# Attention's output turned by transposing transfers instead of TensorE, with the order of small work moved around it

## The edit

Attention's output is no longer turned on TensorE. ScalarE copies `att` to the high half of `att16`, VectorE writes the low half, and two transposing transfers bring them to `aT`, from which the projection reads both halves. The two halves are formed in the step in which the transposes ran before, and the transfers are issued in it, ahead of the residual load. The gate product moves behind the second unit of scores; VectorE's work on x1, its statistics, the gate's logits and the two largest of them, ScalarE's xn2 and its exponential for the weights of the experts, and GpSimd's scatters change their places. VectorE normalises the first unit ahead of the slot numbers, and compares the slot bound with a constant tile in one instruction of another form. Its core:

```diff
-        aT_hi = sb("aT_hi", [P, TT, DC, P], F16)
-        aT_lo = sb("aT_lo", [P, TT, DC, P], F16)
+        att16 = sb("att16", [P, TT, 2 * D], F16)
+        aT = sb("aT", [P, TT, 4, P], F16)
...
+        beyond = sb("beyond", [P, TT * K])
...
+                c = s.back(2)
+                if c.exists():
+                    sp.wait_ge(att_lo_done, c.n + 1)
+                    if after(c.n):
+                        sp.wait_ge(proj_done, c.n)
+                    for t in range(TT):
+                        sp.dma_start_transpose(out=aT[:, t, :, :], in_=att16[:, t, :]).then_inc(aT_turned, 16)
...
-                    scatter(e, 1)
-
-                group_probs(b, 1)
+                    scatter(e, K, 1)
...
+                group_probs(b, 1)
+                if e.exists():
+                    scatter(e, K + 1, 1)
...
-
-                if c.exists():
-                    act.wait_ge(aT_done, c.n + 1)
-                    if after(c.n):
-                        act.wait_ge(proj_done, c.n)
-                    act.activation(aT_hi[:, :, :, :].rearrange("p t c q -> p (t c q)"), ps_b[:, :], ACT.Copy).then_inc(aT_hi_done, 1)
+                a, b, c, e, o = s, s.back(1), s.back(3), s.back(5), s.back(2)
+
+                if e.exists():
+                    act.wait_ge(top_done, e.n + 1)
+                    if after(e.n - 1):
+                        act.wait_ge(scattered[e.par], 16 * TT * K * e.pair)
+                    for t in range(TT):
+                        ins = act.activation(wrd[:, e.par, t, 1:2], top[:, t, 0:1], ACT.Exp, bias=top[:, t, 1:2], scale=-1.0)
+                    ins.then_inc(edl_done, 1)
...
+                if c.exists():
+
+                    act.wait_ge(nb2_done, c.n + 1)
+                    if after(c.n):
+                        act.wait_ge(row_lo_done, c.n)
+                    for t in range(TT):
+                        ins = act.activation(xn2[:, t, :], x1[:, c.par, t, :], ACT.Identity, bias=nb2[:, t:t + 1], scale=rs2[:, t:t + 1])
+                    ins.then_inc(xn2_done, 1)
...
+                if o.exists():
+                    act.wait_ge(norm_done, UNITS * (o.n + 1))
+                    if after(o.n):
+                        act.wait_ge(aT_turned, 16 * TT * o.n)
+                    act.activation(att16[:, :, 0:D], att[:, o.par, :, :], ACT.Copy).then_inc(att_hi_done, 1)
                 probs_copy(b, 1)
-                if d.exists():
-                    act.wait_ge(top_done, d.n + 1)
-                    if after(d.n - 1):
-                        act.wait_ge(scattered[d.par], 16 * TT * K * d.pair)
-                    for t in range(TT):
-                        ins = act.activation(wrd[:, d.par, t, 1:2], top[:, t, 0:1], ACT.Exp, bias=top[:, t, 1:2], scale=-1.0)
-                    ins.then_inc(edl_done, 1)
...
                 if c.exists():
-                    pe.wait_ge(aT_lo_done, c.n + 1)
+                    pe.wait_ge(aT_turned, 16 * TT * (c.n + 1))
...
-                            three(po, aT_hi[:, t, k, :], aT_lo[:, t, k, :], w_hi[:, 3, k, :], w_lo[:, 3, k, :], k == 0, False)
+                            three(po, aT[:, t, k, :], aT[:, t, 2 + k, :], w_hi[:, 3, k, :], w_lo[:, 3, k, :], k == 0, False)
...
+
+                probs_T(b, -1)
+                if b.exists():
+                    scores(b, 1)
                 if d.exists():
                     pe.wait_ge(x2T_turned[d.par], 16 * TT * (d.pair + 1))
-                    if c.exists():
-                        pe.wait_ge(aT_lo_done, c.n + 1)
+                    pe.wait_ge(q_lo_done, min(s.n, NB))
                     for t in range(TT):
                         po = ps_b[:, E * t:E * t + E]
                         for k in range(DC):
                             three(po, x2T[:, d.par, t, k, :], x2T[:, d.par, t, 2 + k, :], g_hi[:, k, :], g_lo[:, k, :], k == 0, False)
                         ins = pe.matmul(po, c16[:, 3, :], brow16[:, B_G:B_G + E], start=False, stop=True)
                     ins.then_inc(gate_done, 1)
-
...
-                probs_T(b, -1)
-                if b.exists():
-                    scores(b, 1)
...
-                    if c.exists():
-                        pe.wait_ge(aT_lo_done, c.n + 1)
...
-                if o.exists():
-                    pe.wait_ge(norm_done, UNITS * (o.n + 1))
-                    if a.exists():
-                        pe.wait_ge(q_lo_done, a.n + 1)
-                    for t in range(TT):
-                        for k in range(DC):
-                            ins = pe.transpose(ps_b[:, P * (DC * t + k):P * (DC * t + k + 1)], att[:, o.par, t, P * k:P * k + P], ident)
-                    ins.then_inc(aT_done, 1)
...
-                if c.exists():
-                    dve.wait_ge(aT_hi_done, c.n + 1)
-                    dve.tensor_tensor(aT_lo[:, :, :, :].rearrange("p t c q -> p (t c q)"), ps_b[:, :],
-                                      aT_hi[:, :, :, :].rearrange("p t c q -> p (t c q)"), ALU.subtract).then_inc(aT_lo_done, 1)
...
-                normalise(b, -2)
+                if b.exists():
+                    least(b, 1)
+                if d.exists():
+                    dve.wait_ge(gate_done, d.n + 1)
+                    if after(d.n):
+                        dve.wait_ge(edl_done, d.n)
+                    dve.tensor_scalar(lg[:, :, :].rearrange("p t e -> p (t e)"), ps_b[:, 0:TT * E], 1.0 / WS, None, ALU.mult).then_inc(lg_done, 1)
+                inverses(b, 0)
...
+                if a.exists():
+                    dve.wait_ge(k_hi_done, a.n + 1)
+                    dve.scalar_tensor_tensor(kc[:, :, 1, :], ps_a[:, 0:DC * SK].rearrange("p (c k) -> p c k", c=DC), 1.0 / WS,
+                                             kc[:, :, 0, :], ALU.mult, ALU.subtract).then_inc(k_lo_done, 1)
+                normalise(b, -2)
+                if c.exists():
+                    dve.wait_ge(stat2_done, c.n + 1)
+                    for t in range(TT):
+                        dve.bn_aggr(mv2[:, t, :], st2[:, t, :]).then_inc(mv2_done, 1)
...
+                if o.exists():
+                    dve.wait_ge(att_hi_done, o.n + 1)
+                    dve.tensor_tensor(att16[:, :, D:2 * D], att[:, o.par, :, :], att16[:, :, 0:D], ALU.subtract).then_inc(att_lo_done, 1)
...
+                normalise(b, 0)
...
-                    dve.tensor_scalar(over[:, :], pos[:, :], float(CAP), 1e6, ALU.is_ge, ALU.mult)
+                    dve.scalar_tensor_tensor(over[:, :], pos[:, :], float(CAP), beyond[:, :], ALU.is_ge, ALU.mult)
...
-                normalise(b, 0)
```

More of the change, by code:

```diff
@@ L273, in moe_kernel @@
         pv_done, norm_done = sem("pv_done"), sem("norm_done")
-        aT_done, aT_hi_done, aT_lo_done = sem("aT_done"), sem("aT_hi_done"), sem("aT_lo_done")
+        att_hi_done, att_lo_done, aT_turned = sem("att_hi_done"), sem("att_lo_done"), sem("aT_turned")
         proj_done, x1_done = sem("proj_done"), sem("x1_done")
@@ L447, in _ @@
             pool.memset(neg_half[:, :], -0.5)
+            pool.memset(beyond[:, :], 1e6)
             pool.memset(spare[:, :], 0.0)
@@ L469, in group_probs, with scatter @@
                                    bcast(gp[:, bb.par, (j % UNITS) // DC, :], 1, HC), ALU.mult).then_inc(mult_done, 1)
-            def scatter(e, t):
-                for k in range(K):
-                    n = K * t + k
+            def scatter(e, first, count):
+                for n in range(first, first + count):
+                    t = n // K
                     pool.indirect_dma_start(
@@ L489, in one_step @@
                 if e.exists():
-                    scatter(e, 0)
+                    scatter(e, 0, K)
                 if a.exists():
@@ L606, in one_step @@
             def one_step(s):
-                a, b, c, d, o = s, s.back(1), s.back(3), s.back(4), s.back(2)
-                if c.exists():
-                    act.wait_ge(aT_done, c.n + 1)
-                    if after(c.n):
-                        act.wait_ge(proj_done, c.n)
-                    act.activation(aT_hi[:, :, :, :].rearrange("p t c q -> p (t c q)"), ps_b[:, :], ACT.Copy).then_inc(aT_hi_done, 1)
+                a, b, c, e, o = s, s.back(1), s.back(3), s.back(5), s.back(2)
[6 more added lines that the diff above has]
+                    ins.then_inc(edl_done, 1)
                 probs_copy(b, -2)
@@ L656, in one_step @@
                                    scale=1.0 / WS).then_inc(q_hi_done, 1)
-                probs_copy(b, 1)
-                if d.exists():
-                    act.wait_ge(top_done, d.n + 1)
-                    if after(d.n - 1):
-                        act.wait_ge(scattered[d.par], 16 * TT * K * d.pair)
-                    for t in range(TT):
-                        ins = act.activation(wrd[:, d.par, t, 1:2], top[:, t, 0:1], ACT.Exp, bias=top[:, t, 1:2], scale=-1.0)
-                    ins.then_inc(edl_done, 1)
-                if c.exists():
-                    act.wait_ge(nb2_done, c.n + 1)
-                    if after(c.n):
```

(30 more changed lines are left out.)

## The computation

```python
def _L0_xattn_ref(query, key_in, value, group_prob, mask, ...):
    q, k, v = ...                                 # projections, split into 16 heads of 16
    logits = jnp.einsum('bhqd,bhkd->bhqk', q, k) / jnp.sqrt(dh) + neg[:, None, :, :]
    attn = jax.nn.softmax(logits, axis=-1) * group_prob[:, None, :, :]
    out = jnp.einsum('bhqk,bhkd->bhqd', attn, v)
    out = out.transpose(0, 2, 1, 3).reshape(query.shape[0], -1, H * dh)
    return out @ wo_k + wo_b

def _L0_ffn_ref(x, ...):
    ...
    pos = ...                                     # place of each pick among the picks of its expert
    valid = pos < C                               # C = ceil(T * K / E * 1.2)
    ...                                           # gelu(xe @ w1 + b1) @ w2 + b2, weighted sum of two

x = x + _L0_xattn_ref(_layernorm(x), ctx_1024, ctx_1024, fside_BxSxS2_0, mask, ...)
x = x + _L0_ffn_ref(_layernorm(x), ...)
```

## Baseline

| | before |
|---|---|
| time, median of 3 (lowest to highest) | 2907.4 us (2903.27 to 2908.15) |
| the profiled execution: time, span | 2905.63 us, 2903.8 us |
| PE, PEld busy | 2806.0 us (97%), 2147.2 us (74%) |
| DVE, ACT, POOL busy | 2079.3 us, 1706.2 us, 1805.8 us |
| mean granted clock of TensorE | 0.991 |
| transfers, hardware queue | 436820 packets, 221.48 MB, 32.3% |

### Its profile

How to read it: one execution, slowest core, us unless ns; L and a number is a source line. 1 busy time by engine, 2 the same in 40 slices (tenths; PEclk the granted TensorE clock), 3 DMA queues, 4 the chain that set the end, 5 groups by cost and what they waited for, 6 DMA issues and landing times.

```text
span 2903.8 us, 73433 instructions
## 1 busy us (share of the span) xinstructions
PE 2806.0 (97%) x26626; PEld 2147.2 (74%) x26626; DVE 2079.3 (72%) x5717; ACT 1706.2 (59%) x4291; POOL 1805.8 (62%) x2188
## 2 busy tenths in 40 slices
PE   6999999999999999579999999999999999999998
PEld 5888888888888888456767767677676767767676
DVE  6888888888888888646566665666657566675664
ACT  5878888888888888534444444444444444444443
POOL 3666666676676776655565565656656566565654
PEclk9999999999999999889999999999999999999999
DMA  2443334333333333275557666667656667666662
GB/s 73 116 116 92 92 92 91 88 94 93 89 91 89 92 92 91 63 146 122 117 123 112 129 118 118 125 111 129 119 119 128 117 121 114 129 120 116 124 112 31
DMA packets 506301, 308.80 MB, mean 106 GB/s; under 512 B 354508, under 2 KB 454580, under 8 KB 505908
## 3 DMA queue, kind: packets, MB, share of 16 engines
q1 hardware_dynamic: 436820, 221.48, 32.3%
q0 software_dynamic: 69120, 82.62, 19.7%
HBM read 164.67 MB, written 76.02 MB: 83 GB/s over the span
## 4 chain that ended last, share of the span: by engine, by line
PE 55%; issue 1%; DVE 1%; ACT 1%; DMA 1%; POOL 0%; SPq 0%; ACTq 0%; POOLq 0%; DVEq 0%
PE ps_s L743 9%; PE ps_s L744 9%; PE ps_s L745 9%; PE ps_t L745 6%; PE ps_t L743 6%; PE ps_t L744 6%; PE ps_v L745 3%; PE ps_v L743 3%; PE ps_v L744 3%; PE ps_c L745 1%; PE ps_c L744 1%; PE ps_c L743 1%; DVE sb_z L1265 0%; ACT sb_g L692 0%; PE ps_b L925 0%
## 5 line engine op out<-in xcount | busy, mean ns | idle before, releaser
L692 ACT ACTIVATE sb_g<-ps_s,sb_b1e 128x512 f32<-128x512 f32 (+1 forms) x768 | 458.3, 601 | 401.2 <-PE ps_s L745 396.1
L743 PE MATMUL ps_s<-sb_xT,sb_w_hi 128*128 128x512 f16 (+1 forms) x1536 | 520.1, 339 | 36.0 <-DMA sb_xT<-sb_xg 25.3
L543 POOL DMA_INDIRECT out_x<-sb_y,sb_toki x320 | 507.4, 1585 | 59.2 <-issue 59.2
L591 ACT ACTIVATE sb_xg<-ps_s,sb_mn 128x77 f32<-128x77 f32 x2048 | 467.2, 342 | 107.5 <-DVE sb_mn L1029 79.8
L744 PE MATMUL ps_s<-sb_xT,sb_w_hi 128*128 128x512 f16 (+1 forms) x1536 | 518.3, 337 | 0.0
L745 PE MATMUL ps_s<-sb_xT,sb_w_lo 128*128 128x512 f16 (+1 forms) x1536 | 518.1, 337 | 0.0
L542 POOL TENSOR_TENSOR sb_spare<-sb_spare 1x1 f32<-1x1 f32 x320 | 186.2, 582 | 519.6 <-ACT sb_y L702 519.6
L702 ACT ACTIVATE sb_y<-sb_z,sb_eww 128x256 f32<-128x256 f32 x320 | 162.7, 508 | 538.0 <-DVE sb_z L1265 538.0
L1245 DVE TENSOR_TENSOR sb_h_lo<-sb_g,sb_h_hi 128x512 f16<-128x512 f32 (+1 forms) x768 | 450.5, 587 | 26.4
L467 POOL TENSOR_TENSOR sb_xg<-sb_xg,sb_gp 128x616 f32<-128x616 f32 x256 | 355.1, 1387 | 159.6 <-ACT sb_xg L591 156.5
L744 PE MATMUL ps_t<-sb_w_lo,sb_h_hi 128*128 128x256 f16 x1536 | 418.7, 273 | 0.0
(11 more groups left out here) (174 smaller groups left out, 6706.7 us busy)
## 6 DMA issues: line engine op xcount, KB each, us to landing
sb_w1st<-in_w SPq DMA_DIRECT2D x32, 1024.0 KB, 5.3
sb_w2st<-in_w SPq DMA_DIRECT2D x32, 1024.0 KB, 5.8
sb_xin<-in_x SPq DMA_DIRECT2D x64, 256.0 KB
sb_res<-in_x SPq DMA_DIRECT2D x64, 256.0 KB, 3.3
out_x<-sb_x SPq DMA_DIRECT2D x64, 256.0 KB, 3.3
token_rows<-sb_rows SPq DMA_DIRECT2D x64, 256.0 KB, 2.8
sb_kblk<-sb_kc SPq DMA_DIRECT2D x512, 9.6 KB
sb_xg<-token_rows,sb_gidx POOLq DMA_INDIRECT x320, 3.1
```

The source lines that it names most:

```text
L543: pool.indirect_dma_start(out, bass.IndirectOffsetOnAxis(toki[0:n, e % NW_SLOTS, j:j + 1], 0), y[0:n, i, :], None, compute_op=ALU.add).the ...
L591: ins = act.activation(ex[:, j % 2, SK * h:SK * h + SK], ps_s[:, h // HB, SK * (h % HB):SK * (h % HB) + SK], ACT.Exp, bias=mn[:, j % 2, h: ...
L692: act.activation(g32[:, f % 2, 0:n], up_bank(f)[:, 0:n], ACT.Gelu, bias=b1e[:, par, f:f + 1], scale=1.0 / WS).then_inc(gelu_done, 1)
L743: pe.matmul(o, a_hi, b_hi, start=first, stop=False)
```

## Measured

The kernel now needs 1.2% more time.

| | before | changed |
|---|---|---|
| time, median (lowest to highest) | 2906.1 us (2903.27 to 2908.15) | 2942.93 us (2925.86 to 2956.77) |
| profiled execution: time, span | 2905.63 us, 2903.8 us | 2948.5 us, 2946.7 us |
| mean granted clock of TensorE | 0.991 | 0.978 |

The ratio is 1.0125 (95% interval 1.0077 to 1.0174): the change made the kernel 1.3% slower, and its time spreads more than that of the kernel before. The loss lies in the attention stage: between the first and the last step's transposes of xn lie 1147.9 us before and 1188.0 us now, 40 of the 43 us by which the spans differ.

The account below looks back on a forecast made before the run. The prediction took TensorE to bound the attention stage: 0.67 us a batch gained less 0.2 given back, put at 0.45, times 64 is 29 us off 2906.1. It predicted 2878 us, range 2856 to 2908.

Parts of the forecast that it names:

- TensorE sets the pace, so what leaves it shortens the step: Attention stage, TensorE busy 496.47 of 500 us: removing four transposes saves 0.47 us a batch, plus 0.2 of waiting, 43 us.
- The moved instructions keep their lengths: Attention stage, work moved within the step: instruction lengths unchanged and the slot comparison as small as before, no size given.
- The path from q to the projection is a tie: Attention step: turned output lands about 613.4, projection would start at 613.2 to 613.5, so some wait comes back.
- The x2T transfers may hold the gate product: SyncE's queue: x2T issued some 2 us later may delay the gate; 0.2 of 0.67 us a batch given back for waits.
- The strongest way to end slower: Attention stage: transfers land 1 us later, holding projection then gate product every step, 0.5 us a batch net loss, 2940 us.

## Review

### Why the prediction was wrong

**The main cause.** The changed kernel takes 2943 us instead of 2906 because the gate product waits for the transfers that turn its rows, x2T. These are issued on the same SyncE queue behind the two new transfers of attention's output. With all transfers kept, but the gate product reading a constant tile without that wait (the choice of experts no longer follows the tokens), the kernel took 2891.6 us: the wait, with what follows from it, costs 51 us. With two transfers that nobody reads added at that place of the queue to the kernel that turns on TensorE, the time rose from 2893.3 to 2930.1 us. With the residual load and the x1 store issued ahead of the new transfers instead of between the two pairs, which brings x2T's issue forward by 1.0 us a step, it fell from 2942.9 to 2904.4 us. Put together, the moved work gained 12 us, the transposes 7, and the transfers cost 57, of which the gate's wait is 51.

**"TensorE sets the pace, so what leaves it shortens the step": true of the kernel before, mis-sized.** The prediction took 0.47 us a batch for the four transposes and 0.2 for the wait ahead of them, 43 us in all. With the transposes gone and no transfers in their place (the projection reads zeros, so attention's output is left out) the kernel took 2886.0 us, against 2893.3 with the transposes and the same order of the other work: 7.3 us. Steps went from 18.2 to 17.9 us, less than half of the 0.67, and two longer steps with half clock took part of that back. Idle time of 3.5 us in 500 says that TensorE is the limit, not how far the next limit lies. It lay 0.3 us away: a chain from VectorE's statistics over GpSimd's normalising factors, ScalarE's xn and exponentials back to the scores, which then waited in nearly every step.

**"The moved instructions keep their lengths", taken as no gain and no loss: wrong by 12 us.** With only the moved work, the first unit's normalising and the slot comparison changed, the kernel took 2893.3 us instead of 2905.2 (ratio 0.996, 0.9946 to 0.9974). The gate product stands behind a unit of scores there, and its waits for x2T fall from 11.8 to 6.6 us in the whole execution, the latter one wait at the stage's end. The slot comparison itself went from 0.17 to 0.15 us. Nor did every length stay: a small VectorE cast near the moved work went from 0.16 to 0.96 us, and the low half, 0.68 us in the prediction, took 0.94. How the 12 us divide among the moved pieces was not tried.

**"The path from q to the projection is a tie": right.** The projection's waits for the turned output are 7.5 us in the whole execution, nearly all of it one wait of 5.2 us.

**"The x2T transfers may hold the gate product": right in kind, and the step that failed.** The prediction gave 0.2 us a batch back for it and for the projection, 13 us (0.67 less 0.2 is 0.47, not its 0.45; that is 1 us in the sum). The gate's wait, with the slow clock behind it, cost 51 us, 0.8 us a batch. The prediction had seen that x2T would be issued some 2 us later, and the trace shows a median of 1.2 us from the finished rows to their issue, where the kernel before had less than 0.1. What it did not do is follow that delay round: gate, xn's transposes, q, q_hi, the halves, both pairs of transfers and the gate again are one loop, so in the steps in which the gate waits a delay is not swallowed by slack but sets the length of the step. It also took a single landing time. In the kernel before, the gate was reached by TensorE 2.7 us after the end of x2T's issue in most steps, and that was TensorE's arrival, not the landing (in the trace the last packets end mostly 0.75 us after it, and the completion signals come mostly 1.2 us after it).

**The clock was left out.** After eight of the gate's waits, 1.4 to 2.9 us long, TensorE's granted clock fell to 0.50 (1.2 GHz) for 3.4 to 10.2 us, 65 us in all; after others, one of 2.2 us among them, it did not, and in the steps of the kernel before it never fell. In one place TensorE was busy 2.19 of 5 us and then ran 28 products in 5 us, where the stretches ahead of the wait had 44 to 76. The four runs of the changed kernel show the price: at a mean clock of 0.987 it took 2925.9 us, at 0.976 it took 2956.8. The difference in clock is 0.011 of 2955 us, 32.5 us at full speed, and the difference in time 30.9. By the same reckoning, an estimate, about half of what the gate's wait costs is not the wait itself but the slow stretch behind it: 35 of the 60 us between the two profiled executions with and without the wait (0.978 against 0.990), 25 of the 51 by the medians of their four runs (0.9795 against 0.988). Of the 37 us that the unread transfers cost, it is 11. No run holds the clock and varies the wait alone.

**The strongest way to end slower** was put at 2940 us, by transfers that land 1 us late and hold the projection and then the gate, and the kernel took 2943. The size was right, partly by chance: the projection is hardly held, the clock was not in it, and all ways to end slower had a chance of 0.12.

### What to carry to other kernels

Work moved from the engine that sets the pace to a transfer queue takes a place in that queue: look at what is issued behind it in the same step, and follow whether that leads back to the engine in a loop. An edit of the order of issue alone moved this kernel by 39 us for 1.0 us a step, and one that put a needed load last cost 63. Even the better order only reached the time of the kernel before; of the kernels with the whole result the fastest was the one with the moved work and the turning left on TensorE, 2893.3 us. Before counting an engine's saved time as gain, find the second limit, and price TensorE's longer waits with the slow clock that followed some of them here.

### What the runs showed of the hardware that was not expected

**The x2T transfers landed late in steps where an instruction packet fell among them.** By the packets in the trace, that transposing pair lands 1.0 us after the end of its issue in most steps of the changed kernel (median of 47), but 2.5 us after it in the 17 steps in which a 16 KB packet of the instruction queue was under way while the second one was issued or just behind; before, 0.75 against 2.1 us. Through the first half of the stage this came in nearly every third step, and every gate wait of more than 1.2 us within the steps falls in such a step. The queues of one such stretch, 590 to 597 us, in which x2T took 4.83 us from issue to landing:

```profile
q1 hardware_dynamic: 1625, 1.20, 112.9%
q0 software_dynamic: 64, 0.00, 1.1%
q8 instruction: 1, 0.02, 0.9%
```

The stretch from 572 to 578 us, with 2.94 us, has no packet of that queue. A packet alone is not enough: in the kernel without attention's transfers 16 of 19 such pairs landed 0.4 to 0.6 us after their issue, and there the packet had mostly ended 0.4 us before the issue did. That the packet is what holds the transfer was not tried by a run. The Trainium skill, "Runtime: NRT & Kernel Launch", section "Instruction fetch mechanics", says that instructions are refilled in 16 KiB blocks by transfers and calls the cost mostly hidden; the trace agrees on the size (210 packets, 3.44 MB), and the late landings are a case in which the cost may not be hidden.

**A tiny VectorE cast stretched to GpSimd's end.** The cast of 128x2 words into `wrd` took 157 ns before and takes 0.96 us on average in 60 of 64 steps now. Rows of VectorE's groups and of GpSimd's timeline:

```profile
L1191 DVE CAST sb_wrd<-sb_topi 128x2 f32<-128x2 uint32 x26 | 24.8, 955 | 0.0
```

```profile
571.28 1.39 POOL L476 TENSOR_TENSOR sb_xg<-sb_xg,sb_gp 128x616 f32<-128x616 f32 x1 [1.57 <-ACT sb_xg L601]
```

In those 60 steps it began while this GpSimd product ran, and ended 22 to 30 ns after it. In the kernel before no cast met that product. The Trainium skill, "Advanced Engine Details and Errata", section "Mode Summary", says that VectorE's second SBUF port is shared with GpSimd and that instructions using it block each other; the trace of the cast fits that. The low half of `att` was longer beside this product too (0.96 us on average, against mostly 0.69 in the seven steps without it); whether for the same reason is not shown. The 0.8 us more stand in the chain that limits the kernel without transfers; what it would gain without them was not tried.
